# Second attention of a fused block: scores also computed keys-on-partitions, probabilities no longer transposed

**Profile.** The page is one execution under the profiler, slowest core; times in us unless marked ns, Lnnn a source line. Parts: engine busy times, 40 slices in busy tenths (PEclk is TensorE's granted clock), DMA queues, the critical chain, the costliest instruction groups (busy, mean ns, idle before and its releaser), DMA issues. The chain is left out here.

```text
span 1495.1 us, 28528 instructions
## 1 busy us (share of the span) xinstructions
PE 1377.2 (92%) x10782; PEld 1120.8 (75%) x10782; DVE 971.4 (65%) x1564; ACT 745.9 (50%) x1881; POOL 426.3 (29%) x473
## 2 busy tenths in 40 slices
PE   6998789989989999987999999999779999999388
PEld 6998778979889898865888888888556666666144
DVE  4363277777767767565232256578567999998597
ACT  4231167766757767763111110113157777777396
POOL 0010001101010110010110232232358888887324
PEclk9999889999999999999999999999889999999789
DMA  6742454553544536464445452112332222221023
GB/s 224 244 155 85 90 126 117 139 146 77 145 110 120 147 96 167 125 197 150 166 167 197 157 210 99 56 36 84 113 81 65 62 64 64 63 64 43 1 85 141
DMA packets 127910, 174.93 MB, mean 117 GB/s; under 512 B 27799, under 2 KB 96919, under 8 KB 127792
## 3 DMA queue, kind: packets, MB, share of 16 engines
q1 hardware_dynamic: 127792, 173.26, 39.9%
HBM read 86.94 MB, written 35.29 MB: 82 GB/s over the span
## 5 line engine op out<-in xcount | busy, mean ns | idle before, releaser
L1148 ACT ACTIVATE a_prob<-a_psS,a_negmax 128x256 f32<-128x256 f32 x512 | 236.7, 483 | 158.6 <-DVE a_negmax L1063 158.4
L1063 DVE TENSOR_REDUCE a_negmax<-a_psS 128x4 f32<-128x1024 f32 x128 | 154.1, 1204 | 68.1 <-PE a_psS L956 66.5
L881 POOL COPY a_recip<-a_recip_head 128x256 f32<-128x256 f32 x64 | 25.6, 400 | 526.5 <-DVE a_recip_head L1113 526.5
L931 PE MATMUL a_psQ<-a_xT_hi,wide 128*128 128x256 f32 x912 | 170.9, 288 | 0.4
L1375 PE MATMUL m_psY<-wide,m_a_hi 128*128 128x512 f32 x512 | 159.3, 393 | 6.8 <-DVE m_a_lo L1423 6.8
L1375 PE MATMUL m_psY<-w_ffn,m_a_hi 128*128 128x512 f32 x512 | 158.3, 390 | 0.0
L966 PE MATMUL a_psT<-ident,a_prob 128*128 128x128 f32 x1024 | 138.0, 279 | 14.1 <-issue 6.1
L931 PEld LDWEIGHTS a_psQ<-a_xT_hi,wide 128*128 128x128 f32 x912 | 138.7, 189 | 9.1 <-issue 5.9
L1165 ACT COPY a_probT<-a_psT 128x512 f32<-128x512 f32 x208 | 115.8, 609 | 36.7 <-PE a_psT L966 35.6
L966 PEld LDWEIGHTS a_psT<-ident,a_prob 128*128 128x128 f32 x1024 | 116.7, 143 | 23.0 <-issue 12.7
L931 PE MATMUL a_psQ<-a_xT_lo,wide 128*128 128x256 f32 x456 | 127.5, 280 | 0.0
(11 more groups left out here) (233 smaller groups left out, 3013.9 us busy)
## 6 DMA issues: line engine op xcount, KB each, us to landing
a_q_stack<-a_q_hi SPq DMA_DIRECT2D x128, 128.0 KB, 2.6
a_q_stack<-a_q_lo SPq DMA_DIRECT2D x128, 128.0 KB, 2.6
c_raw<-lay_ctxT SPq DMA_DIRECT2D x16, 512.0 KB, 4.8
rows<-in_x SPq DMA_DIRECT2D x8, 1024.0 KB, 6.4
scratch_o<-a_oT SPq DMA_DIRECT2D x16, 512.0 KB, 3.0
m_x<-in_x SPq DMA_DIRECT2D x8, 1024.0 KB, 5.9
scratch_x<-m_x SPq DMA_DIRECT2D x8, 1024.0 KB, 5.1
b_q_stack<-b_q_hi SPq DMA_DIRECT2D x64, 128.0 KB, 2.3
```

Of the source, the lines that this page charges most:

```text
L881: nc.gpsimd.tensor_copy(recip[:, t % 2], recip_head[:, t % 2].unsqueeze(3).broadcast_to([P, TT, JH0, HD0])).then_inc(recip_ready, 1)
L931: last = nc.tensor.matmul(bank[:, 0:S], w[:, kt, t * P:(t + 1) * P], a[:, kt, :], start=(kt == 0 and w is wq.hi and a is xT_hi), stop=(kt ...
L1063: nc.vector.tensor_reduce(negmax[:, n % 2, :], psS[:, bank:bank + 2, :].rearrange("p a (j k) -> p (a j) k", k=S), AX_X, ALU.max, negate=Tr ...
L1148: last = nc.scalar.activation(prob[:, n % 2, j, :], psS[:, 2 * (n % 2) + j // 2, (j % 2) * S:(j % 2 + 1) * S], ACT.Exp, bias=negmax[:, n % ...
```

**Old kernel.**

| | before |
|---|---|
| profiled execution | 1496.8 us |
| its span | 1495.1 us |
| PE / DVE / ACT / POOL busy, share of the span | 92% / 65% / 50% / 29% |
| first load of the stage to its last row maximum | 1070.8 to 1410.3 us |
| first of the stage's score matmuls, last of them | 1091.3, 1381.4 us |
| granted TensorE clock, 1110 to 1385 us | 1.00 |
| first use of the quantisation scale in the last layer | 1417.8 us |
| 1 MB load of `rows`, from issue to landing | 6.4 us (median) |

**Reference program.**

```python
b = query.shape[0]
q = _conv1x1(query, Wq, bq)                      # einsum('od,bdn->bon') + bias, D = 256, N = 1024
k = jnp.einsum('bdn,nk->bdk', _conv1x1(key, Wk, bk), proj_k)      # K = 64
v = jnp.einsum('bdn,nk->bdk', _conv1x1(value, Wv, bv), proj_v)
q = q.reshape(b, HD, H, -1); k = k.reshape(b, HD, H, -1); v = v.reshape(b, HD, H, -1)   # HD = H = 16
scores = jnp.einsum('bdhn,bdhk->bhnk', q, k) / HD ** 0.5
prob = jax.nn.softmax(scores, axis=-1)
x = jnp.einsum('bhnk,bdhk->bdhn', prob, v)
return _conv1x1(x.reshape(b, HD * H, -1), Wm, bm)
# caller: x = x + tanh(g) * this(layernorm(x), ctx, ctx); then an fp8-quantised matmul with W (1024 x 1024)
```

**Change tried.** The scores are computed twice. Once as before with positions on the partitions, from the high parts alone, 512 columns per matmul, and only to get the maxima. A second time turned, keys of a head pair on the partitions and 512 positions as columns, from a stack of high, low and high parts of the query with the negated maxima as two more rows; ScalarE exponentiates these straight into the layout that the value matmul takes. The sums come from a matmul with a table of ones, and the reciprocals are spread over the channels by a matmul. A batch has four steps (two channel tiles by two halves of the positions); the query of the next batch and the output of the batch before share one PSUM bank; the program is unrolled. Projection weights come laid out, and the last layer's weight is loaded when that layer begins.

```diff
--- before.py
+++ after.py
+    PAIRS1, STACKED, TILES = NH1 // 2, 3 * 2 * HD1, 4
+    ROWS = STACKED + 2
+    PJ = PAIRS1 // CT1
...
+    BANKS = 2
+    def tile_of(k):
+        return k % CT1, k // CT1
+    def output_of(b, k):
+        return (b - 1, *tile_of(k))
...
+        psP = es.enter_context(nc.psum_tensor("b_psP", [P, 2, HALF_N], F32))
+        psS = es.enter_context(nc.psum_tensor("b_psS", [P, BANKS, HALF_N], F32))
         psQ = es.enter_context(nc.psum_tensor("b_psQ", [P, HALF_N], F32))
+        psO = es.enter_context(nc.psum_tensor("b_psO", [P, HALF_N], F32))
+        psM = es.enter_context(nc.psum_tensor("b_psM", [P, HALF_N], F32))
+        psB = es.enter_context(nc.psum_tensor("b_psB", [P, HALF_N], F32))
...
+        STEPS = [(b, k) for b in range(-1, B + 1) for k in range(TILES)]
+        def real(b):
+            return 0 <= b < B
+        def scored_tile(b, k):
+            return (b + 1, k - 1) if k else (b, TILES - 1)
...
+            def stack_query(a, h):
+                if a:
+                    sp.wait_ge(psP_full, PJ * (TILES * (a - 1) + 2 * h + 2))
+                sp.wait_ge(q_lo_ready, TILES * a + 2 * h + 2)
+                cols, slots = slice(h * HALF_N, (h + 1) * HALF_N), slice(2 * h, 2 * h + 2)
+                pairs = plain(q_stack).rearrange("p (t j) n -> p j t n", t=CT1)
+                for part, src in enumerate((q_hi, q_lo, q_hi)):
+                    for j in range(PJ):
+                        sp.dma_start(pairs[part * 2 * HD1:(part + 1) * 2 * HD1, j, :, cols],
+                                     plain(src)[j * 2 * HD1:(j + 1) * 2 * HD1, slots, :]).then_inc(q_stacked[h], 16)
+            def stack_shift(a, h):
+                if a:
+                    sp.wait_ge(psP_full, PJ * (TILES * (a - 1) + 2 * h + 2))
+                sp.wait_ge(shift_ready, 2 * a + h + 1)
+                for e in range(2):
+                    sp.dma_start(plain(q_stack)[STACKED + e:STACKED + e + 1, :, h * HALF_N:(h + 1) * HALF_N],
+                                 plain(shift)[e * PAIRS1:(e + 1) * PAIRS1, h, :]).then_inc(shift_stacked[h], 16)
...
+                    load_keys(b + 2)
+                if k == 2 and real(b + 1):
+                    stack_query(b + 1, 0)
+                if k == 0 and real(b):
+                    stack_query(b, 1)
+                if k == 1 and real(b):
+                    stack_shift(b, 1)
+                if k == 3 and real(b + 1):
+                    stack_shift(b + 1, 0)
...
+                sb_, sh_ = (b - 1, 1) if k == 0 else (b, 0)
+                if k % 2 == 0 and real(sb_):
+                    low_reciprocals(sb_, sh_)
+                if real(b + 1):
+                    low_query(b + 1, k)
+                if k == 2 and real(b + 2):
+                    block_keys(b + 2)
+                ob, t, h = output_of(b, k)
+                if real(ob):
+                    add_output(outputs, ob, t, h)
+                    outputs += 1
+                if k == 0 and real(b - 2):
...
+            def scores(a, k, i):
+                t, h = tile_of(k)
+                n = 4 * (TILES * a + k) + i
+                if i == 0:
+                    pe.wait_ge(q_ready, TILES * a + k + 1)
+                    if k < CT1:
+                        pe.wait_ge(kbd_ready, CT1 * a + t + 1)
+                if n >= BANKS:
+                    pe.wait_ge(max_ready, n - BANKS + 1)
+                nc.tensor.matmul(psS[:, n % BANKS, :], q_hi[:, k, i * P:(i + 1) * P], kbd[:, a % 2, t, :, :].rearrange("p h k -> p (h k)"),
+                                 start=True, stop=True).then_inc(scores_full, 1)
...
+            def turn_shift(a, h):
+                pe.wait_ge(max_ready, 4 * (TILES * a + 2 * h + 2))
+                spread_tiles = 4 * a + 2 * h - 3
+                if spread_tiles > 0:
+                    pe.wait_ge(o_ready, spread_tiles)
+                for i in range(4):
+                    last = nc.tensor.transpose(psB[0:NH1, i * P:(i + 1) * P], negmax[:, h, i].rearrange("p e t j -> p (e t j)"), ident[:, :])
+                last.then_inc(shift_full, 1)
...
+            def turned_scores(b, k, j):
+                t, h = tile_of(k)
+                n = PJ * (TILES * b + k) + j
+                if j == 0 and t == 0:
+                    pe.wait_ge(q_stacked[h], QDMAS * (b + 1))
+                    pe.wait_ge(shift_stacked[h], 32 * (b + 1))
+                    if k == 0:
+                        pe.wait_ge(kT_ready, b + 1)
+                if n >= 2:
+                    pe.wait_ge(exp_done, n - 1)
+                nc.tensor.matmul(psP[:, n % 2, :], kT[0:ROWS, b % 2, t * PJ + j, :, :].rearrange("p e k -> p (e k)"),
+                                 q_stack[0:ROWS, t * PJ + j, h * HALF_N:(h + 1) * HALF_N], start=True, stop=True
+                                 ).then_inc(psP_full, 1)
...
+            def values(b, k):
+                t, h = tile_of(k)
+                n = TILES * b + k
+                if k == 0:
+                    pe.wait_ge(v1_loaded[b % 2], 16 * (b // 2 + 1))
+                pe.wait_ge(exp_done, PJ * (n + 1))
+                if n:
+                    pe.wait_ge(o_copied, n)
+                for j in range(PJ):
+                    last = nc.tensor.matmul(psO[j * 2 * HD1:(j + 1) * 2 * HD1, :], v1[:, b % 2, t * PJ + j, :], probT[:, j, :],
+                                            start=True, stop=True)
+                last.then_inc(psO_full, 1)
+                if t == 0 and n:
+                    pe.wait_ge(recip_ready, n // 2)
+                for part in range(2):
+                    for j in range(PJ):
+                        last = nc.tensor.matmul(psM[j * 2 * HD1:(j + 1) * 2 * HD1, 0:S], sum_of[:, part, t, :],
+                                                probT[:, j, part * S:(part + 1) * S],
+                                                start=(t == 0 and part == 0), stop=(t == CT1 - 1 and part == 1))
+                last.then_inc(sums_full, 1)
...
+            def spread_reciprocals(b, h, t):
+                n = 2 * b + h
+                if t == 0:
+                    pe.wait_ge(recip_low, n + 1)
+                    pe.wait_ge(shift_ready, min(n + 2, 2 * B))
+                    if n:
+                        pe.wait_ge(o_ready, 2 * n)
+                else:
+                    pe.wait_ge(shift_ready, min(n + 3, 2 * B))
+                    pe.wait_ge(o_ready, 2 * n + 1)
+                for part in range(2):
+                    nc.tensor.matmul(psB[:, part * S:(part + 1) * S], spread[:, t, part, :], recip_hi[:, :], start=True, stop=False)
+                    last = nc.tensor.matmul(psB[:, part * S:(part + 1) * S], spread[:, t, part, :], recip_lo[:, :],
+                                            start=False, stop=True)
+                last.then_inc(psB_full, 1)
...
+            def output(n, b, t, h, dt):
+                if dt == 0:
+                    if n == 0:
+                        pe.wait_ge(wm_loaded, 16)
+                    else:
+                        pe.wait_ge(y_ready, n)
+                    pe.wait_ge(q_ready, min(TILES * (b + 2) + 2 * h + t, TILES * B))
+                    pe.wait_ge(o_ready, 4 * b + 2 * h + 2)
+                last = nc.tensor.matmul(psQ[:, :], wmT[:, dt, t * P:(t + 1) * P], o[:, dt, h * HALF_N:(h + 1) * HALF_N],
+                                        start=(dt == 0), stop=(dt == CT1 - 1))
+                if dt == CT1 - 1:
+                    last.then_inc(out_full, 1)
...
+            outputs = 0
+            for b, k in STEPS:
+                sa, sk = scored_tile(b, k)
+                ob, t, h = output_of(b, k)
+                asked, scored, turned, put = real(b + 1), real(sa), real(b), real(ob)
+                sb_, sh_ = ((b - 1, 1), (b - 1, 1), (b, 0), (b, 0))[k]
+                spreads = real(sb_)
+                for half in range(2):
+                    for i in (2 * half, 2 * half + 1):
+                        if turned:
+                            turned_scores(b, k, i)
+                        if scored:
+                            scores(sa, sk, i)
+                    if half == 0:
+                        if k == 1 and real(b):
+                            turn_shift(b, 1)
+                        if k == 3 and real(b + 1):
+                            turn_shift(b + 1, 0)
+                        for dt in range(CT1):
+                            if put:
+                                output(outputs, ob, t, h, dt)
...
+                if spreads and k % 2:
+                    spread_reciprocals(sb_, sh_, 1)
                 for dt in range(CT1):
...
+                    if asked:
+                        query(b + 1, k, dt)
+                if turned:
+                    values(b, k)
+                if spreads and k % 2 == 0:
+                    spread_reciprocals(sb_, sh_, 0)
...
+            def maximum(a, k, i):
+                t, h = tile_of(k)
+                n = 4 * (TILES * a + k) + i
+                if a and i == 0 and t == 0:
```

(282 more changed lines are left out.)

384 lines of the change are left out of this document (84 added, 300 removed).

**Outcome.** Slower: a run takes 4.0% more time than it did.

The changed kernel takes 1554.09 us (median of four runs, 1550.81 to 1555.46) against 1493.37 us for the kernel before (median of four, one run more than above): a ratio of 1.0401, 95% interval 1.0376 to 1.0426. It is 4% slower, about 60 us, and lies outside the range that was given. The profiled execution took 1550.81 us, its span is 1548.9 us.

What follows compares the result with a forecast made beforehand. TensorE (49.16 of 50 us busy) and VectorE (47.83) bound it together; 34.5 us a batch against 36.9 saves 19 us over eight batches, first and last batch about 10 more, giving 1468 us, from 1436 to 1500.

Steps and rivals of the forecast that it cites:

- TensorE's work: Main loop: queries, outputs, two score passes, spreading, values, sums and small transposes need 33 to 34 us a batch on TensorE.
- The 32-row matmuls: Value matmuls of the loop: eight of 128 columns took 0.57 us before, so they were expected to overlap at 512 columns too.
- Values and sums: Main loop: 16 matmuls of 512 columns for values and as much again for sums, about 9 us a batch.
- the 32 score matmuls of 512 columns: Scores of a batch on TensorE: at 0.14 us per 256 columns they were to cost about 7.5 us.
- the way to a slower kernel that the prediction named: 32-row matmuls of 512 columns fail to overlap; values and sums cost 18 us, ending near 1535 us; slower overall had chance 0.17.
- the allowance for VectorE's order: End of a step: VectorE waits for spread reciprocals, then does norm work while maxima hold TensorE up; 1 us a batch.
- Prologue and tail: The parts before and after the batch loop, taken as equal in both kernels.
- about 10 for the first and the last: Loop ends: the first batch has no outputs and the last no queries, which saves about 10 us more.
- the forecast that it lands in time: Tail: the last layer's weight, loaded later, should land while the scale is being found.

**Why the prediction was wrong.**

The main cause of the slowdown is the order of VectorE's instructions, in which the maxima of one step stand behind norm work and a wait of the step before. With that order changed and all work kept, the kernel took 1483.71 us where the changed kernel took 1554.09, and the time fell below the 1491.91 us of the kernel before, measured beside it. A smaller second cause is ScalarE's order: putting the output copy ahead of the reciprocal copy took off another 10 us, to 1473.78. The two overlap: with ScalarE's order alone changed the kernel took 1522.43 us, 32 less than the changed kernel.

**TensorE's work came out right.** The forecast was 33 to 34 us a batch against 36.9 before. With both orders changed, two steps took 16.48 us, which makes 33.0 for the four steps of a batch. The 32-row matmuls overlapped: the four value matmuls of a step (512 columns each, eight records in the trace) took 0.88 us from start to start, while the two full-width ones of a query tile (four records) took about 1.9. Values and sums came to 7.4 us a batch, below the forecast's 9. One term was right by luck: the forecast priced the 32 score matmuls of 512 columns at 7.5 us from a row of 0.14 us per 256 columns, which gives 9.0; in the trace one takes 0.23 to 0.24 us, which does give 7.5. So the way to a slower kernel that the prediction named, no overlap there and 1535 us, did not occur; the kernel was slower for another reason.

**The step that failed is the allowance for VectorE's order: 1 us a batch.** The mechanism was named (VectorE waits for the spread reciprocals at the end of a step, then does norm work, and two score banks run out), but it was not worked through. In the loop TensorE waited 32.1 us for maxima and 21.0 us for the output copy, 53.1 us or 6.6 us a batch. Three things were missing. The low keys, which VectorE forms from keys that ScalarE writes first, make it wait in one step of each batch, 34.6 us in all, a second place where maxima come late. The reciprocal of 256 columns takes 1.75 us on VectorE; what that costs the kernel was not tried by itself. And ScalarE's copy of that reciprocal stands ahead of the output copy which frees the bank for the next query, so a late VectorE holds TensorE by a second way.

**The clock was not in the sum.** Behind six waits of 2.4 us for the output copy, a query tile took 2.9 to 3.8 us, where one takes 1.88 at full clock. Behind late maxima it happened at times: 3.10 us at a mean granted clock of 0.60 after a wait of 3.22 us, but 1.88 at 1.00 after one of 2.10. So TensorE spent part of the loop at the lower of its two levels (1.2 and 2.4 GHz). The Trainium skill, "TensorE: Matmul & The Clock Gate", section "What's actually happening", says that the array's clock is throttled when idle and released by activity; by that rule a wait can cost again behind its end, and the 3.10 us above agree with it. The price stands in the loop, from the first to the last turned score, of the changed kernel and of the one with both orders changed (length, then busy us with instructions for PE, PEld, DVE, ACT and POOL, granted clock, DMA share, GB/s):

```profile
1101.60:1433.90 332.30, 271.48 (x1388) 126.74 (x1388) 195.58 (x270) 157.98 (x286) 103.38 (x95) 0.93 0.36 81
```

```profile
1097.60:1355.40 257.80, 246.44 (x1389) 124.21 (x1388) 182.21 (x270) 157.41 (x287) 105.42 (x95) 0.99 0.46 105
```

For the same matmuls TensorE was busy 25.0 us longer, at a clock of 0.93 against 0.99, and idle 49.5 us longer. So of the 74.5 us between the two loops a third is slower matmuls, and the rest is waiting.

From 1120 to 1340 us the granted clock was 0.93 in the changed kernel, 1.00 before, and 1.00 again with VectorE's whole order changed; with the low keys alone moved it was 0.96, with the norm work alone moved 0.91. These two halves of the order gave 25 and 27 us, less together than the 70 us of the whole. Measured on the loops, 24.9 and 24.6 against 63.4, the two fall short by 13.9 us: 8.1 of it is idle time of TensorE and 5.8 its busy time, so the clock is part of that and not all.

**Prologue and tail were not equal.** The stations of three traces, in us:

(The first turned scores of the new kernels are set beside the first transposes of the probabilities in the kernel before.)

| | before | changed | both orders changed |
|---|---|---|---|
| first load to first transposes or turned scores | 26.2 | 33.7 | 31.4 |
| from there to the last of them | 294.5 | 332.3 | 257.8 |
| to the maximum over all row maxima | 19.1 | 27.5 | 28.4 |
| to the first use of the scale | 7.2 | 9.9 | 10.1 |
| to the end | 77.3 | 77.6 | 78.1 |

The loop lost 37.8 us, and the ends another 18.6 (7.5, 8.4 and 2.7). (The stage also began 2.9 us earlier in the changed kernel and 4.6 with both orders changed.) Even with both orders changed the ends give back about 17 of the 36.7 us that the loop gains. So it is in part luck that its 1473.78 us come near the 1468 that was forecast: by the forecast, 34.5 us a batch less about 10 for the first and the last, the loop takes 266 us; it took 257.8 (of those 10 about 6 came, as eight times 33.0 is 264), and the ends, forecast as equal, took the gain back. In the prologue each of four steps runs query, copy, scores and maxima one behind the other, at a granted clock of 0.67 from 1080 to 1101 us in the changed kernel. Of the last layer's weight, the forecast that it lands in time held: the first matmuls on it waited for ScalarE's copy of their other operand. Why the scale comes 2.7 to 2.9 us later was not tried. In the changed kernel the load is issued at 1461.4 us and lands 8.3 us later, and GpSimd's reduction over the partitions begins at 1470.2. In all six kernels that load the weight there, the reduction begins 0.3 to 1.4 us after the landing; no run moved the load, so the cause stays open.

**What to carry to other kernels.**

When a rewrite takes work off a full engine, write out the queue of the engine that becomes the partner: an instruction that waits late in a step holds everything behind it, and what frees a buffer should stand ahead of what merely has to be done. Put work for other batches into a wait, not behind it. When two causes make the same engine wait, take both away before judging either: here either half of VectorE's order, changed alone, left the granted clock at 0.91 to 0.96 and brought 25 to 27 us, and both together brought 1.00 and 70 us.

**What the hardware showed.**

A reciprocal of 256 columns took 1750 ns on VectorE, where the 16-column one before took about 250 ns: (1750 - 250) / 240 = 6.2 ns a column, against 676 / 512 = 1.3 for the maximum. The first is an estimate, as it takes the fixed part of the two reciprocals to be equal. The Trainium skill, "VectorE: DVE Perf Modes", section "First, the fixed hardware budget", describes the reciprocal as an iterated divide with a repeat count of 8. The trace shows a price a column of nearly five times the maximum's; it does not show the repeats.

VectorE did not pass its waiting low keys: it idled 34.6 us there in eight batches. In one of them two small copies of the norm's moments stand behind the low keys; the last value they read was written at 1284.54 us, and they ran at 1292.44, when the low keys were done. The Trainium skill, "TensorE: Matmul & The Clock Gate", section "Architectural detail: the array is 16× 32×32, not 1× 128×128", calls the queues of VectorE and ScalarE strictly first in, first out; the trace agrees.

The 32 norm passes of 512 columns took 27.5 us in the changed kernel, 15.8 with VectorE's order changed and 20.3 with both orders changed, the same instructions at other times. The one of 1.49 us at 1257.16 in the changed kernel ran while GpSimd multiplied keys and added an output; that GpSimd slowed it was not tried by itself.
